# Two dense matmuls ahead of each sixteen 64-row matmuls in an adjacency build

**Profiler page.** How to read it: one execution, slowest core, us unless ns; L and a number is a source line. 1 busy time by engine, 2 the same in 40 slices (tenths; PEclk the granted TensorE clock), 3 DMA queues, 4 the chain that set the end, 5 groups by cost and what they waited for, 6 DMA issues and landing times. The chain is left out here.

```text
span 3346.8 us, 43120 instructions
## 1 busy us (share of the span) xinstructions
PE 1830.0 (55%) x12048; PEld 1010.8 (30%) x12048; DVE 2007.4 (60%) x9226; ACT 740.8 (22%) x1618; POOL 1111.9 (33%) x1136
## 2 busy tenths in 40 slices
PE   2699997999889998999968788000000000000000
PEld 1455554555535554555544344000000000000000
DVE  7777774576534442111135323268888988889886
ACT  1477771000000000001001101022222222222322
POOL 6720000000000002300000004677777777777751
PEclk8555557999989999999989799555555555555555
DMA  3256668999698885988678357322222222222210
GB/s 105 100 245 257 263 263 309 334 331 318 222 316 275 273 276 167 337 274 274 222 236 254 102 183 251 87 54 55 55 54 55 54 55 55 55 54 55 51 39 15
DMA packets 332361, 584.29 MB, mean 175 GB/s; under 512 B 29681, under 2 KB 303407, under 8 KB 325783
## 3 DMA queue, kind: packets, MB, share of 16 engines
q1 hardware_dynamic: 289094, 489.50, 42.2%
q0 software_dynamic: 39168, 90.90, 10.5%
q10 hardware_dynamic: 3920, 2.03, 0.2%
HBM read 454.84 MB, written 127.54 MB: 174 GB/s over the span
## 5 line engine op out<-in xcount | busy, mean ns | idle before, releaser
L1159 PE MATMUL bank<-l_slot,parts 128*128 128x512 f16 (+1 forms) x6300 | 1240.9, 356 | 69.3 <-DMA l_slot<-adj 47.7
L1542 POOL DMA_INDIRECT g_ring<-table,g_source x764 | 726.2, 951 | 262.4 <-issue 235.0
L1159 PEld LDWEIGHTS bank<-l_slot,parts 128*128 128x128 f16 x6300 | 555.5, 99 | 685.2 <-DMA l_slot<-adj 50.0
L736 PE MATMUL bank<-b_hot_code_b,b_hot_low_b 64*128 64x125 f16 x3136 | 380.5, 402 | 38.8 <-DVE b_hot_code_b L672 17.3
L1283 DVE SCALAR_TENSOR_TENSOR l_acc<-bank,rcnt,l_acc 128x128 f32<-128x128 f32 x300 | 85.4, 344 | 493.4 <-PE bank L1170 493.2
L1199 ACT ACTIVATE l_sums<-bank,unscales 128x512 f32<-128x512 f32 (+1 forms) x126 | 79.8, 633 | 1315.7 <-PE bank L1159 1315.7
L647 ACT ACTIVATE b_batch<-bank 128x1000 f16<-128x1000 f32 x316 | 295.9, 1002 | 122.1 <-PE bank L736 121.7
L1604 ACT ACTIVATE parts<-g_ring,g_c 128x128 f32<-128x128 f32 x764 | 227.4, 386 | 413.3 <-DVE g_c L1762 413.3
L736 PEld LDWEIGHTS bank<-b_hot_code_b,b_hot_low_b 64*128 64x128 f16 x3136 | 238.0, 148 | 181.1 <-ACT b_batch L647 68.6
L1778 DVE SCALAR_TENSOR_TENSOR bank<-bank,g_ab,parts 128x128 f32<-128x128 f32 x876 | 242.6, 351 | 57.3 <-ACT parts L1604 51.7
L1380 POOL DMA_DIRECT2D sum_adj<-l_total x14 | 11.9, 852 | 716.9 <-DVE l_total L1273 716.9
(11 more groups left out here) (279 smaller groups left out, 2035.1 us busy)
## 6 DMA issues: line engine op xcount, KB each, us to landing
l_slot<-adj SPq DMA_DIRECT2D x90, 1664.0 KB, 7.5
l_slot<-adj SPq DMA_DIRECT2D x90, 1536.0 KB, 7.0
adj<-b_batch SPq DMA_DIRECT2D x49, 2000.0 KB, 8.4
l_slot<-sum_adj SPq DMA_DIRECT2D x18, 1664.0 KB, 9.4
l_slot<-sum_adj SPq DMA_DIRECT2D x18, 1536.0 KB, 9.5
g_ring<-table,g_source POOLq DMA_INDIRECT x764, 2.5
sum_adj<-l_total POOLq DMA_DIRECT2D x6, 1664.0 KB
l_column<-sum_adj SPq DMA_DIRECT2D x6, 1664.0 KB, 11.9
```

Of the source, the lines that this page charges most:

```text
L736: last = pe.matmul(area(v, j)[:, n * P:n * P + C], hot_low[rows, k % 2, :, i], hot_code[rows, k % 2, :, i], start=True, stop=True)
L1159: one = pe.matmul(bank, now[:, a, part, :], slot[hb % slots][:, 0:n, (a - a0) * NB:(a - a0 + 1) * NB], start=(k == 0 and a == 0 and part = ...
L1542: pool.indirect_dma_start(l.ring[:, k, t, :], None, table, bass.IndirectOffsetOnAxis(l.source[:, k, t:t + 1], 0)) \
```

**Old kernel.**

| what | before |
|---|---|
| median of three runs | 3351.47 us |
| the profiled execution, its own time | 3349.02 us |
| its span in the trace | 3346.8 us |
| mean granted TensorE clock | 0.72 of full speed |
| TensorE busy (matmuls) | 1830.0 us, 55% |
| VectorE busy | 2007.4 us, 60% |
| ScalarE busy | 740.8 us, 22% |
| GpSimd busy | 1111.9 us, 33% |
| adjacency build | about 111 to 522 us of the span |
| TensorE idle behind it, ahead of layer 0's first matmul | 17.60 us, waiting for a transfer |

**Computes.**

```python
def _rgcn_conv(h, src, dst, edge_types, W, root, bias):
    seg = dst * R + edge_types
    msg = h[src]
    sums = jax.ops.segment_sum(msg, seg, num_segments=N_NODES * R)
    sums = sums.reshape(N_NODES, R, -1)
    cnt = jax.ops.segment_sum(jnp.ones((src.shape[0],), h.dtype), seg, num_segments=N_NODES * R).reshape(N_NODES, R, 1)
    mean = sums / jnp.maximum(cnt, 1.0)
    return jnp.einsum('nrd,rde->ne', mean, W) + h @ root + bias
...
x = x + _L0_gnn_ref(h, edge_index, edge_type_5, L0_gnn_weights, L0_gnn_roots, L0_gnn_biases)
...
```

**Change tried.** Before each group of sixteen matmuls (eight in the last two steps), and behind the waits that guard its PSUM areas, TensorE runs one extra matmul for each area that the group writes. Its weights are a 128 x 128 float16 identity, its moving operand 512 columns of a float16 tensor of features that stays in SBUF. It writes the first 512 of the 1024 columns of the area; the group's own matmuls, each of which begins a new sum, then write over what anyone reads of it.

```diff
@@ -597,7 +597,8 @@
 
 def build_adjacency(nc, m):
 
-    banks, adj = m["banks"], m["adj"]
+    banks, adj, ident_h = m["banks"], m["adj"], m["ident_h"]
+    dense = m["parts"][0][:, 0:2, :, :].rearrange("p t h d -> p (t h d)")
     count_to, low_t, code_t, rel_v, cnt, rcnt = (m[k] for k in ("count_to", "low_t", "code_t", "rel_v", "cnt", "rcnt"))
     with stage(nc, "b_") as (sb, sem):
 
@@ -729,6 +730,8 @@
                             by_act_at, by_dve_at = evacuated(*at)
                             pe.wait_ge(by_act, by_act_at)
                             pe.wait_ge(by_dve, by_dve_at)
+                        for j in range(halves):
+                            pe.matmul(area(v, j)[:, 0:4 * D], ident_h[:, :], dense, start=True, stop=True)
                         for n in range(8):
                             i = v * 8 + n
                             for j in range(halves):
```

**Estimate beforehand.** The prediction took TensorE at half clock to bound the adjacency build; 1.2 us x 48 steps = 58 us plus some 3 us of tail gave 3351 - 61 = 3290 us, stated as 3292, range 3268 to 3522.

**Outcome.** Change in run time: +5.1%.

With the change the kernel takes 3522.55 us (median of four runs, 3521.22 to 3529.18), against 3352.97 us before (median of four as well): a ratio of 1.051, 95% interval 1.0496 to 1.0524. It is slower by 170 us.

The account below looks back on a forecast made before the run.

Parts of the forecast that it names:

- That TensorE bounds the adjacency build: In the build's steady stretch, TensorE at granted clock 0.50 binds: busy 367 of 389 us, VectorE 306, ScalarE 291.
- The step that failed first: In the adjacency build, two dense matmuls per group lift the clock lastingly from 0.50; given a chance of about 0.6.
- The reason given for a rise: Layer 0 starts with 128-row, 512-column matmuls; clock there 0.92, then 1.00, with 58 of them in 12 us.
- The step that failed behind it: In each build group at full clock, sixteen thin matmuls need about 0.95 us, the dense pair 0.43: 1.4 instead of 2.0.
- the forecast gain: Build steps shorten by 1.2 us x 48 = 58 us, plus some 3 us in the tail: 61 us; faster 0.60.
- The way to the other side: Clock stays 0.50 in the build: 200 groups each up to 0.85 us longer, 170 us, about 3520 us; slower 0.37.
- the forecast had 6.8: A build step of four groups takes 6.8 us instead of 8.0, from VectorE 6.3, ScalarE 6.1 and hand-overs.

**Why the prediction was wrong.**

The forecast was 3292 us, with a range up to 3522 and 0.37 for slower; the kernel took 3522.55 us, slower and just above that range. Point by point:

- That TensorE bounds the adjacency build was right. Before the change it was busy 367 of 389 us there; after it 573.80 of 574. What is added to it lengthens the kernel, but for the 0.1 us a group that it waited for evacuations before, and the stages behind kept their 2823 us (2825 before).
- The step that failed first: two dense matmuls ahead of sixteen thin ones were to lift the granted clock from 0.50 to 1.00. It stayed at 0.50 for the whole build. It is not the weights: with dense features instead of the identity the clock was 0.50 as well and the time 3529.05 us. It is the mix of dense and thin work: with eight of them a group the clock was 0.71 in the mean of the first 4 us and 1.00 from there on, and it fell back to 0.50 in the last two steps, where four dense matmuls (0.97 us) stood ahead of eight thin ones (1.9 us). The number of dense ones alone does not decide: with the same four ahead of eight thin ones that took 0.56 us, because their operands were contiguous, the clock stayed at 1.00. The reason given for a rise, the start of the first graph layer, showed dense matmuls back to back and nothing else in between; it could not say what two of them do that hold TensorE for 0.97 of 2.91 us.
- The step that failed behind it, and that the forecast gain rested on as well, is a cost: sixteen thin matmuls were to take 0.95 us at full clock, half of the 1.9 us at half clock. At 1.00 they took 1.94 us, as at 0.50. Their operands lie 64 bytes apart from one column to the next, and that sets the pace: with contiguous operands, as many matmuls of the same size take 0.56 us at 1.00 and keep TensorE busy 1.02 instead of 2.00 us at 0.50. So a lasting rise would not have brought the forecast gain either. An estimate from the run with eight dense matmuls: at 1.00 eight of them take 1.83 us and four 0.97, so two would take about 0.54. That gives 1.94 + 0.54 = 2.48 us a group against 2.03 before, 0.45 x 192 = 86 us slower than before.
- The Trainium skill has this in "SBUF — State Buffer", section "Door 1: The DMA port swizzle": SBUF has lines of 16 bytes, at least two hits in a line are needed to absorb the access latency, and how far one can stride for free depends on the type, 8 elements for bf16. The operands here are float16, of the same size. A step of 64 bytes puts each element in a line of its own, and the trace agrees: 1.94 against 0.56 us for sixteen at full clock. The reason behind the slow reads is the page's; the runs show only that the layout makes the difference.
- The way to the other side was sized right: 0.85 us for each of 200 groups, 170 us, about 3520 us. Measured: a dense pair holds TensorE 0.97 us, of which 0.85 are columns at 1.2 GHz and about 0.12 does not go with the columns (with 128 columns each the pair took 0.33 us, 0.21 of it columns); that this is the first weight load is likely and was not taken apart. About 0.1 us of waiting per group is swallowed. The forecast had neither, and that they cancel is luck. From the first group (118.39 us before, 118.20 after) to the tail (507.50 and 675.63) a group takes 2.027 us before and 2.903 after: 0.876 x 192 = 168 us. From there to the first graph layer's first matmul it is 30.5 us before and 37.3 after, about 7 more. These 175 us, less the 1.4 by which the layers and all behind them were shorter, are the 173.6 us between the two profiled executions; the medians differ by 170.
- That the kernel would gain some 60 us if TensorE stopped binding was of the right size. With contiguous operands and no dense matmul TensorE does stop binding, and the kernel takes 3279.22 us, 71 less than the 3350.45 beside it (one run each). From the first matmul of the build (117.8 us) to the tail (442.75) its 48 steps take 6.77 us each, against 8.11 before; the forecast had 6.8. But what frees TensorE is the layout and not the clock, which is 0.50 in that run too.

The main cause of the slowdown: each group of sixteen matmuls has two more in front of it whose 1024 columns run at 1.2 GHz on the engine that bounds the build, 0.97 us more work and 0.88 us more time, 192 times, plus the half groups at the end. Cutting the two to 128 columns each gave 3401.34 us: the cost follows the columns, 0.83 ns each, but for the 0.12 us. The clock that was to pay for them did not rise, and had it risen it would not have sped up the thin matmuls.

What stays open: whether the strided weights or the strided moving operand costs more, since both were made contiguous at once; how the clock would go between two and eight dense matmuls in a full group, which wasn't tried; whether two would lift it with contiguous thin matmuls; and whether contiguous thin matmuls keep it up because they are over sooner or because they count for more themselves (without any dense ones they left it at 0.50). The runs with contiguous operands count other elements, so they show what the layout costs TensorE and not a kernel that can be used.

**What to carry to other kernels.**

Before work is added to raise TensorE's clock, see whether the matmuls that bind depend on the clock at all: compare the distance of two starts with their columns at the granted clock, and look at the strides of both operands; here 0.12 us a matmul came from reads 64 bytes apart, at either clock, where contiguous reads gave 0.035 at full clock. Extra matmuls on the engine that binds cost their columns at once and nearly in full (0.88 of 0.97 us a group), so that the gain has to be shown on a kernel where the clock is up, and not read from one that runs dense matmuls only. A lever to try first in such a stage is a layout of the one-hots in which a matmul's columns are contiguous, if VectorE can write it at the same cost; whether it can was not tried.

**What the runs showed of the hardware that was not expected.**

- The granted clock stayed at 0.50 with TensorE recorded as busy 100% of the time: with two dense matmuls in each 2.91 us, and with 128-row matmuls of 125 strided columns and nothing else. "TensorE: Matmul & The Clock Gate" of the Trainium skill, section "What's actually happening", says that the clock follows how busy TensorE has been lately; by that rule these two runs would have risen if busy meant the busy time of the profile. They did not, so the recorded busy time is not the measure.
- Thin matmuls with strided operands took 1.94 us for sixteen at 1.2 and at 2.4 GHz; with contiguous ones 0.56 us at 2.4 GHz, 35 ns each. The time that sixteen keep TensorE busy is 2.00 and 2.01 us at the two clocks for strided and 1.02 and 0.63 us for contiguous ones: only the contiguous ones follow the clock.
- A strided matmul took 0.224 us at 1.2 GHz with 128 rows, and 0.224 us with 64 rows of one row group in the last steps of the kernel before. Only where matmuls of two row groups alternate is the mean 0.12 us.
- Four dense matmuls ahead of eight thin ones let the clock fall to 1.2 GHz where the thin ones took 1.9 us, and kept it at 2.4 GHz where they took 0.56 us.
